# Attention kernel: input regions by rows, and output products on 32 tiles of 128 tokens

**Profiler page.** How to read it: one execution, slowest core, us unless ns; L and a number is a source line. 1 busy time by engine, 2 the same in 40 slices (tenths; PEclk the granted TensorE clock), 3 DMA queues, 4 the chain that set the end, 5 groups by cost and what they waited for, 6 DMA issues and landing times.

```text
span 709.1 us, 11804 instructions; the slowest of 8 cores (705.4 to 709.1 us)
## 1 busy us (share of the span) xinstructions
PE 662.7 (93%) x3954; PEld 349.4 (49%) x3954; DVE 447.9 (63%) x548; ACT 361.8 (51%) x1387; POOL 94.3 (13%) x54
## 2 busy tenths in 40 slices
PE   1598889989999999999999999999999999999996
PEld 0244334545555555555555545555555555566553
DVE  4247499996666656666666666666666655566672
ACT  2233725674444455555555444444555555555571
POOL 3003003121111010111111111111011111111110
PEclk9999999999999999999999999999999999999999
DMA  6999994765766564455456666555533433343423
GB/s 140 191 190 309 177 193 106 189 154 129 132 133 133 133 133 115 98 130 127 110 105 130 127 122 133 133 133 132 130 83 75 99 84 78 87 103 94 130 71 74
DMA packets 124268, 91.19 MB, mean 129 GB/s; under 512 B 101936, under 2 KB 110256, under 8 KB 124208
## 3 DMA queue, kind: packets, MB, share of 16 engines
q1 hardware_dynamic: 115760, 82.05, 49.0%
q0 software_dynamic: 8448, 8.39, 8.5%
HBM read 57.39 MB, written 16.78 MB: 105 GB/s over the span
## 4 chain that ended last, share of the span: by engine, by line
PE 75%; DVE 9%; ACT 9%; issue 3%; DMA 3%; SPq 1%; DVEq 0%; ACTq 0%
PE p_p L245 16%; PE p_f L406 15%; PE p_p L263 14%; PE p_f L395 12%; PE p_p L288 11%; ACT sm L345 6%; PE p_a L375 3%; PE p_s L315 3%; DMA x<-x 2%; DVE sm L330 2%; DVE nmx L337 2%; ACT att L385 1%; DVE xn L475 1%; DVE wft_b L473 1%; DVE bst L175 1%
## 5 line engine op out<-in xcount | busy, mean ns | idle before, releaser
L345 ACT ACTIVATE sm<-sm,nmx 122x128 f32<-122x128 f32 x544 | 211.2, 393 | 28.4 <-DVE nmx L337 28.4
L422 POOL TENSOR_TENSOR xr<-xr,brow 122x1024 f32<-122x1024 f32 (+1 forms) x34 | 81.5, 2400 | 525.9 <-DMA xr<-x 477.6
L245 PE MATMUL p_p<-xnt,wq_b 128*128 128x488 bf16 (+1 forms) x576 | 127.5, 369 | 1.2 <-ACT xnt L224 1.2
L395 PE MATMUL p_f<-wft_b,xnt 128*122 128x512 bf16 x544 | 126.3, 386 | 2.0 <-DVE xr L428 2.0
L263 PE MATMUL p_p<-xnt,wk_b 128*128 128x512 bf16 (+1 forms) x576 | 127.6, 367 | 0.0
L253 ACT ACTIVATE qt<-p_p,bq 128x488 bf16<-128x488 f32 (+1 forms) x72 | 46.4, 644 | 155.5 <-PE p_p L245 155.5
L406 PE MATMUL p_f<-wo_b,att 128*122 128x512 bf16 x544 | 124.6, 382 | 0.0
L288 PE MATMUL p_p<-wv_b,xnt 128*128 128x512 bf16 x544 | 123.3, 380 | 0.0
L274 DVE TENSOR_SCALAR kt<-p_p,bias_sb 128x512 bf16<-128x512 f32 (+1 forms) x64 | 45.6, 716 | 103.6 <-PE p_p L263 85.5
L345 ACT ACTIVATION_READ_ACCUMULATOR sm<-sm,nmx 122x1 f32 x544 | 103.8, 191 | 0.0
L358 DVE TENSOR_TENSOR en<-sm,rec 122x1024 bf16<-122x1024 f32 x68 | 89.4, 1314 | 11.6 <-DVE rec L352 11.4
(11 more groups left out here) (55 smaller groups left out, 266.2 us busy)
## 6 DMA issues: line engine op xcount, KB each, us to landing
x<-x SPq DMA_DIRECT2D x34, 512.0 KB, 5.4
xr<-x SPq DMA_DIRECT2D x34, 512.0 KB, 5.5
out<-xr SPq DMA_DIRECT2D x33, 448.0 KB
wq_b<-wq POOLq DMA_DIRECT2D x4, 512.0 KB, 13.5
wk_b<-wk POOLq DMA_DIRECT2D x4, 512.0 KB, 24.3
xr<-wft SPq DMA_DIRECT2D x4, 512.0 KB, 8.8
wv_b<-wv POOLq DMA_DIRECT2D x4, 512.0 KB, 16.0
wo_b<-wo POOLq DMA_DIRECT2D x4, 512.0 KB, 26.3
```

The lines of the kernel that those rows point to most:

```text
L245: q.do("tensor", lambda e, k=k: e.matmul(bank[:, 0:TQ * nw], w_b["wq"][:, k * H + 128 * c:k * H + 128 * c + 128], block_cols(b, k)[:, 0:nw ...
L345: q.do("scalar", lambda e, h=h: e.activation(sm[hf][0:TQ, KW * h:KW * h + KW], sm[hf][0:TQ, KW * h:KW * h + KW], AF.Exp, bias=nmx[hf][0:TQ ...
L395: q.do("tensor", lambda e, k=k, jh=jh: e.matmul(p_f[0:TQ, 512 * jh:512 * jh + 512], xw(b, k, w, 3, 3 + TQ), w_b["wft"][:, k * H + 512 * jh ...
L422: q.do("gpsimd", lambda e: e.tensor_tensor(xr[i % NR][0:n, :], xr[i % NR][0:n, :], brow[0:n, :], ALU.add), ("xrb", i))
```

**Timings so far.**

| | before |
|---|---|
| time, median of 3 runs | 709.81 us (709.71 to 710.6) |
| the profiled execution | 710.68 us, span of its slowest core 709.1 us |
| TensorE busy | 662.7 us, 93% |
| VectorE busy | 447.9 us, 63% |
| ScalarE busy | 361.8 us, 51% |
| GpSimd busy | 94.3 us, 13% |
| TensorE busy in the first 20 us | 2.02 us |
| load of `wk`, one DMA, median from issue to landing | 24.3 us |
| mean granted TensorE clock of that core | 0.995 |

**Reference program.**

```python
xn = layernorm(x)                                  # x: (2, 16384, 1024) float32
q, k, v = xn @ w_q + b_q, xn @ w_k + b_k, xn @ w_v + b_v
# 16 heads of 64; each token attends to itself and 3 tokens on either side
scores = einsum('bhsd,bhskd->bhsk', q, k_win) / sqrt(64)
attn = softmax(where(valid, scores, -inf))
att = einsum('bhsk,bhskd->bhsd', attn, v_win).reshape(b, s, h)
scale = max(mean(abs(weight)), 1e-5)               # weight: (1024, 1024)
w_t = clip(round(weight / scale), -1, 1) * scale
return x + att @ w_o + b_o + xn @ w_t.T
```

**Patch.** The 4096 + 6 input rows of a core are now 33 tiles of 128 rows without overlap, each loaded and normalised once. A region holds the five tiles that a block of four windows can touch, and a tile on the edge of two blocks is transposed into both regions. Query and key projections read one run of 488 and 494 columns; value projections and output products read 128 columns from where their rows start. The attention results of all windows go into a ring of 256 tokens, from which output products are made for 32 tiles of 128 tokens; a step makes the tile whose last token its window holds, and two steps (0 and 21) make none. Stores are one DMA of 128 rows. Ahead of the loop, the loads of rows and weights come in another order, both query projections run before the first key projection, all sums of absolute ternary weights are made on ScalarE, and four of the eight ternary conversions move into step 0.

The diff, cut to its core (removed lines of the functions shown above are mostly left out):

```diff
+BQ = BW * TQ
+BK = BQ + KW - TQ
+NL = 33
+NO = OWN // KW
+RT = 5
+RC = RT * KW
+AR = 2 * KW
+ROWS = NL * KW
...
+def first_tile(b):
+    return BQ * b // KW
+def last_tile(b):
+    return (TQ * (BW * b + nwin(b)) + KW - TQ - 1) // KW
+def out_block(t):
+    return min(b for b in range(NB) if first_tile(b) <= t and t + 1 <= last_tile(b))
+def out_step(t):
+    return (KW * t + KW - 1) // TQ
...
-        xnt = [sb(f"xnt{k}", 8 * BW * KW, BF16) for k in range(3)]
-        qt = [sb(f"qt{k}", 8 * BW * TQ, BF16) for k in range(2)]
-        kt = [sb(f"kt{k}", 8 * BW * KW, BF16) for k in range(2)]
+        xnt = [sb(f"xnt{k}", 8 * RC, BF16) for k in range(3)]
+        qt = [sb(f"qt{k}", 8 * BQ + 8, BF16) for k in range(2)]
+        kt = [sb(f"kt{k}", 8 * BK, BF16) for k in range(2)]
         v_sb = [sb(f"v{k}", H, BF16) for k in range(2)]
...
-        wst = sb("wst", H, F32)
         idm = sb("idm_sb", 128, BF16)
-        att = [sb(f"att{k}", 8 * TQ, BF16) for k in range(2)]
+        att = sb("att", 8 * AR, BF16)
...
+        def rows_of(b, c, row, n):
+            lo = c * RC + row - KW * first_tile(b)
+            return xnt[b % 3][:, lo:lo + n]
...
+        def x_at(r):
+            return {3: sm[0], 4: sm[1]}.get(r, x_sb[r % NX])
+        def x_load(r):
+            if r >= 5:
+                q.need("sync", ("xn", {6: 0, 7: 1}.get(r, r - NX)))
+            q.dma("sync", f"x{r % 5}", lambda e: e.dma_start(
+                x_at(r)[:, :], x_h[KW * r:KW * r + KW, :]), ("x", r))
...
+        xn_read = {r: [] for r in range(NL)}
+        def region_free(eng, b):
+            if b == 2:
+                q.need(eng, ("ternk", 4), ("ternk", 5))
+            if b >= 3:
+                t = max(t for t in range(NO) if out_block(t) == b - 3)
+                q.need(eng, ("f", t), ("v", BW * (b - 3) + BW - 1), ("qk", b - 3))
+        def region_at(b, r):
+            lo = KW * (r - first_tile(b))
+            return xnt[b % 3][:, :].rearrange("p (c n) -> p c n", c=8, n=RC)[:, :, lo:lo + KW]
+        def xn_by_dma(b, r):
+            q.need("sync", ("xn", r))
+            region_free("sync", b)
+            q.dma("sync", f"t{b % 3}{r - first_tile(b)}", lambda e: e.dma_start_transpose(region_at(b, r), xn[r % 2][:, :]),
+                  ("xnt", b, r))
+            xn_read[r].append(("xnt", b, r))
...
+        def xn_by_pe(r, *blocks):
+            q.need("tensor", ("xn", r), "idm")
             if t_last:
                 q.need("tensor", t_last[-1])
             for c in range(8):
                 q.do("tensor", lambda e, c=c: e.transpose(
...
+                    p_t[:, KW * c:KW * c + KW], xn[r % 2][:, 128 * c:128 * c + 128], idm[:, :]),
+                    ("txn", r) if c == 7 else None)
+            xn_read[r].append(("txn", r))
+            for b in blocks:
+                q.need("scalar", ("txn", r))
+                q.do("scalar", lambda e, b=b: e.copy(
+                    region_at(b, r), p_t.rearrange("p (c n) -> p c n", c=8, n=KW)), ("xnt", b, r))
+                t_last.append(("xnt", b, r))
...
         def q_job(b, c):
             n, bank = next_bank()
-            nw = nwin(b)
-            q.need("tensor", ("w", "wq", c // 4), *[("xnt", BW * b + w) for w in range(nw)])
+            m = TQ * nwin(b)
+            q.need("tensor", ("w", "wq", c // 4), *[("xnt", b, r) for r in tiles_of(b)])
             for k in range(8):
                 q.do("tensor", lambda e, k=k: e.matmul(
-                    bank[:, 0:TQ * nw],
+                    bank[:, 0:m],
                     w_b["wq"][:, k * H + 128 * c:k * H + 128 * c + 128],
-                    block_cols(b, k)[:, 0:nw, 3:3 + TQ],
+                    rows_of(b, k, BQ * b + 3, m),
                     start=(k == 0), stop=(k == 7)), ("pj", n) if k == 7 else None)
...
         def k_job(b, c, by="vector"):
             n, bank = next_bank()
-            nw = nwin(b)
-            q.need("tensor", ("w", "wk", c // 4), *[("xnt", BW * b + w) for w in range(nw)])
+            m = TQ * nwin(b) + KW - TQ
+            q.need("tensor", ("w", "wk", c // 4), *[("xnt", b, r) for r in tiles_of(b)])
             for k in range(8):
                 q.do("tensor", lambda e, k=k: e.matmul(
-                    bank[:, 0:KW * nw],
+                    bank[:, 0:m],
                     w_b["wk"][:, k * H + 128 * c:k * H + 128 * c + 128],
-                    block_cols(b, k)[:, 0:nw, :],
+                    rows_of(b, k, BQ * b, m),
                     start=(k == 0), stop=(k == 7)), ("pj", n) if k == 7 else None)
...
         def v_job(i, jh):
             b, w = divmod(i, BW)
             n, bank = next_bank()
-            q.need("tensor", ("w", "wv", jh), ("xnt", i))
+            q.need("tensor", ("w", "wv", jh), *[("xnt", b, r) for r in tiles_of(b)])
             for k in range(8):
                 q.do("tensor", lambda e, k=k: e.matmul(
-                    bank, xw(b, k, w, 0, KW),
+                    bank, rows_of(b, k, TQ * i, KW),
                     w_b["wv"][:, k * H + 512 * jh:k * H + 512 * jh + 512],
                     start=(k == 0), stop=(k == 7)), ("pj", n) if k == 7 else None)
...
         def scores(i, hf):
             b, w = divmod(i, BW)
+            q.need("tensor", "qt0")
             for c in range(4 * hf, 4 * hf + 4):
-                q.need("tensor", ("q", b, c), ("k", b, c))
+                q.need("tensor", ("q", b, min(c + 1, 7)), ("k", b, c))
             if i >= 1 or hf:
                 q.need("tensor", ("sadd", i, 0) if hf else ("sadd", i - 1, 1))
             for c in range(4 * hf, 4 * hf + 4):
                     col = 512 * par + KW * (c % 4)
                     rows = slice(64 * par, 64 * par + 64)
                     q.do("tensor", lambda e, c=c, col=col, rows=rows: e.matmul(
-                        p_s[0:TQ, col:col + KW],
-                        qt[b % 2][rows, c * BW * TQ + w * TQ:c * BW * TQ + w * TQ + TQ],
-                        kt[b % 2][rows, c * BW * KW + w * KW:c * BW * KW + w * KW + KW],
+                        p_s[:, col:col + KW],
+                        qt[b % 2][rows, c * BQ + w * TQ:c * BQ + w * TQ + KW],
+                        kt[b % 2][rows, c * BK + w * TQ:c * BK + w * TQ + KW],
...
         def att_evict(i, hf):
+            n = own_rows(i)
             q.need("scalar", ("av", i, hf))
...
+            if i == 0:
+                q.need("scalar", ("ternk", 7))
+            if TQ * i + n > AR:
+                q.need("scalar", ("o", (TQ * i + n - 1 - AR) // KW))
+            done = 0
+            while done < n:
+                at = (TQ * i + done) % AR
+                m = min(n - done, AR - at)
+                q.do("scalar", lambda e, done=done, at=at, m=m: e.copy(
+                    att[:, :].rearrange("p (c n) -> p c n", c=8, n=AR)[:, 4 * hf:4 * hf + 4, at:at + m],
+                    p_a[:, 0:4 * TQ].rearrange("p (c n) -> p c n", c=4, n=TQ)[:, :, done:done + m]),
+                    ("att", i, hf))
+                done += m
+        def f_proj(t):
+            b = out_block(t)
+            q.need("tensor", "wft", *[("xnt", b, r) for r in (t, t + 1)])
+            if t >= 1:
+                q.need("tensor", ("out", t - 1))
             for k in range(8):
                 for jh in range(2):
                     q.do("tensor", lambda e, k=k, jh=jh: e.matmul(
...
+                        p_f[:, 512 * jh:512 * jh + 512], rows_of(b, k, KW * t + 3, KW),
                         w_b["wft"][:, k * H + 512 * jh:k * H + 512 * jh + 512],
...
+                        start=(k == 0), stop=False), ("f", t) if (k == 7 and jh == 1) else None)
+        def o_proj(t):
+            i = out_step(t)
             q.need("tensor", ("w", "wo", 0), ("w", "wo", 1), ("att", i, 0))
             for k in range(8):
                 if k == 4:
                     q.need("tensor", ("att", i, 1))
+                lo = k * AR + KW * t % AR
                 for jh in range(2):
...
+                    q.do("tensor", lambda e, k=k, jh=jh, lo=lo: e.matmul(
+                        p_f[:, 512 * jh:512 * jh + 512], att[:, lo:lo + KW],
                         w_b["wo"][:, k * H + 512 * jh:k * H + 512 * jh + 512],
...
         def wf_tern(j, k):
...
+            up = w_b["wft"][:, k * H:(k + 1) * H]
+            dn = brow[:, 512 * (j % 2):512 * (j % 2) + 512].bitcast(BF16)
+            q.need("vector", "wthr")
...
         x_load(0)
         q.dma("sync", "ci", lambda e: e.dma_start(idm[:, :], id_h[:, :]), "idm")
...
+        for r in (1, 2, 3):
+            x_load(r)
         constant_load()
...
+        q.need("gpsimd", ("x", 2))
         weight_load("wq", 0)
         weight_load("wq", 1)
+        q.need("sync", ("w", "wq", 0))
+        x_load(4)
+        consts()
+        stats(0)
+        rstd(0)
+        for r in range(1, 4):
+            stats(r)
+            normalise(r - 1)
+            rstd(r)
+            xn_by_pe(r - 1, 0)
+        bias_forms()
+        normalise(3)
+        for r in (5, 6, 7):
+            x_load(r)
```

(212 more changed lines are left out.)

103 lines of the change are left out of this document (11 added, 92 removed).

**Estimate beforehand.** From about 160 us on, TensorE was taken to set the time. 709.8 less 11.5 (steps), 5.5 (step 21) and 6 (start) gave 686.8 us; predicted 687 us, range 677 to 698.

**Outcome.** New time over old: 1.0157, so slower.

| | before | after |
|---|---|---|
| time, median of 4 runs | 710.2 us | 721.54 us (720.57 to 721.79) |
| ratio | | 1.0157, 95% interval 1.0139 to 1.0174 |
| span of the slowest core in the profiled execution | 709.1 us | 719.0 us |
| TensorE busy | 662.7 us | 649.6 us |
| mean granted TensorE clock of that core | 0.995 | 0.960 |

A forecast was written before the change was run, and what follows sets the result against it.

The forecast's parts named there:

- a gain of 6 us at the start: Start: sums leave VectorE, half the ternary weights move later, x3 waits for no buffer; 6 us less idle TensorE time.
- the stretch of the first steps: Step 0's products lie where VectorE is busy 19.02 of 20 us; taking them away there gives nothing.
- The way to a slower end that was named: TensorE stands 24.3 us for late key weights, value projections pay 4 us: 715 us; chance of slower 0.04.
- The steps: Steps 4 to 31, 28 counted as bound by TensorE: 0.41 us less each, 11.5 us in all.
- The keys' 18 columns fewer: Key projections, two per step, shrink from 512 to 494 columns: 0.12 us a step.
- The wider output products: Output products' stationary operand becomes 128 wide: 216 ns a matmul for 225, 32 x 9 ns or 0.29 us a step.
- The step without an output tile: Step 21 sheds about 7 us of products, leaving TensorE some 12.4 us; 5.5 us counted as gain.
- VectorE's mean of 12.5 us: Bound taken for step 21: VectorE's busy share, 129.27 / 200 of the 19.4 us step.

**Why the prediction was wrong.**

It said 687 us; the kernel took 721.5 against 710.2 before.

**The failed step: a gain of 6 us at the start.** The prediction reasoned that the same megabytes must still arrive, that sums and conversions leave VectorE's crowded stretch, and so that TensorE idles less. It counted the work of each engine and the bytes, and never followed the new order of the instructions through the queues. Main cause of the outcome: TensorE starved ahead of step 4, the first step of the loop that also makes query and key projections. That step began at 183.15 us in place of 160.77, 22.4 us later, though the first query jobs began 6.0 us earlier. Two orders made nearly all of it:

- The normalisation of rows 4 to 7. Each row needs two small ScalarE operations, 0.3 us each. Row 4's stood behind the evictions of query jobs that had waited for weights, row 5's behind the copy of row 4's transposes, and those of rows 6 and 7 behind the eviction of a query job which TensorE could only run after the row ahead. TensorE stood four times, 2.5 to 2.9 us, and the two query jobs between ran at the half clock, 3.46 us for 1.82. With the rows staggered, and nothing else changed, the kernel took 707.6 us, 13.9 us less. In the kernel before, all eight query jobs ran ahead of these rows, and key jobs, whose results VectorE evicts, filled the time between them. The Trainium skill, page "TensorE: Matmul & The Clock Gate", section "Architectural detail: the array is 16× 32×32, not 1× 128×128", says that ScalarE and VectorE take their queues strictly in order; the trace agrees, with statistics done at 32.3 us and used at 36.45.
- The four ternary conversions in step 0. Nine microseconds of VectorE stood ahead of step 2's mask, and a wait of SyncE for the last of them held back a transpose that was ready at 122.7 us until 133.3. With the four back ahead of the loop alone the kernel took 713.6 us, 8.0 us less; with only SyncE's wait moved, 717.2, 4.3 less. The prediction had named the stretch of the first steps (100 to 120 us before) as one where VectorE is busy 19.02 of 20 us, and then took the move of conversions into it for a gain.

With both orders mended, and SyncE's loads moved too, the kernel took 699.6 us, and step 4 began at 162.5 us: 20.7 of the 22.4 us came back. What holds the rest, and the head start of the first query jobs, stays open.

**The way to a slower end that was named (a stand of TensorE of 24.3 us for key weights asked for late, and 4 us for slower loads of the value projections) did not come; only its place, the start, was right.** The key weights arrived in time: the key jobs ran on from the query jobs at 72.8 us with no wait, and with both orders mended at 58.8 us with none either. The loads of the value projections, from any row, stayed at 98 ns.

**The steps: right in size, partly for the wrong reason.** Expected were 0.41 us a step, 11.5 us in all; from step 4 to step 31 the kernel gained 13.9 us, 11.7 without the step told below. Three steps in four went from 19.05 to 18.65, the fourth from 19.40; the last six gained less, 0.2 to 0.3 us each. The keys' 18 columns fewer gave what was expected (1.73 to 1.67 us per job, 0.12 a step). The wider output products did not: 9 ns a matmul was expected, by setting their 225 ns beside the 216 of key jobs, but 16 matmuls went from 3.60 to 3.56 us, 2.5 ns each or 0.08 us a step in place of 0.29. The right mate was the value projection, also 16 matmuls of 512 columns, loaded in 98 ns before the change too: it takes 3.56 us. The weight load overlaps the matmul ahead of it, so most of its 36 ns had cost nothing. The rest came from what was not counted: score products, whose loads went from 122 to 128 columns (0.74 to 0.66 us a step), attention products, whose shapes did not change (0.73 to 0.67), query jobs, which now read one run of columns (1.67 to 1.65 each), and a wait of 0.38 us in every fourth step that went away. The reasons of these small gains were not tested one by one. The Trainium skill, same page, section "Weight-path perf modes — Fast Weight Load (FWL) and DoubleRow", has the fast load on when the weights are 128 columns and not FP32; the trace agrees, 100 ns for 128 columns against 136 for 122, and shows how little of it reaches a stream of 512-column matmuls.

**The step without an output tile: 2.2 us in place of 5.5.** Steps 20 and 21 together were 14.80 + 20.33 us against twice 18.65. Timeline of TensorE after:

```profile
514.62 0.40 PE L414 MATMUL p_a<-et,v 128*64 128x122 bf16 x8 [3.10 <-ACT att L431]
514.96 3.27 PE L283 MATMUL p_p<-xnt,wq_b 128*128 128x488 bf16 x8
```

With about 7.1 us of products gone, TensorE reached its next attention product before ScalarE had evicted the one ahead, stood 3.1 us, and the next query job then ran at the half clock, 3.27 us for 1.82. The prediction bounded the step by VectorE's mean of 12.5 us and not by the chain from scores through mask, maximum, exponentials and evictions, which took 6.8 us here, from 507.7 to 514.5. (Its bound gives 19.4 - 12.5 = 6.9 us; why it counted 5.5 it does not say.)

**The end** lost 1.4 us: the last ternary product took 5.30 us in place of 3.64, at the half clock.

**What to carry to other kernels.**

In a start-up with waits between all engines, follow each engine's queue in its new order: a small operation behind a large one that itself waits for the small one's successor makes a circle that no sum of busy times or bytes shows. A DMA queue that also issues what is on the critical path must not hold a wait for late work; put such loads behind the transposes. To price a wider operand, compare with a group of the same count, columns and order whose load is already the short one, and not with the nearest row.

**What the runs showed of the hardware.**

Idle time of TensorE cost more than itself. The granted clock has two levels here, 2.4 and 1.2 GHz. In the kernel after, six groups of 8 or 16 matmuls behind waits ran wholly or partly at the lower one, by their lengths (the granted clock from 40 to 60 us was 0.52 of full in the mean): two query jobs ahead of the loop (3.46 us each against 1.82), step 1's value projection (5.28 against 3.63) and ternary product (5.83 against 3.63), a query job behind the step without an output tile (3.27 against 1.82) and the last ternary product (5.30 against 3.63), 10.2 us more in all, where the kernel before has one such group (5.35 against 3.67). Long runs were slowed in part in both: the second block's 64 query matmuls took 15.22 us before and 14.93 after, against 13.39 with both orders mended. The length of the wait just ahead does not tell it alone: 1.98 us stood ahead of the last ternary product after, and 2.02 us ahead of the same product before, which ran in 3.64.

In projections and output products 128 stationary columns loaded in 98 to 101 ns, from any starting row, and 122 in 134 to 136; the 64 of the attention products took 108 to 110, more than 128. In a stream of 512-column matmuls the difference between 122 and 128 was worth 2.5 ns. Why value and output products take 222.5 ns a matmul (3.56 / 16), while key jobs of the same 512 columns took 216, stays open.
